# Attention on eight cores: every second block of key rows comes to the mixtures by DMA

### Which function is being tuned?

```python
x = L0_attn_hidden_states                       # (1, 8192, 2048), float32
mask = (i % 10 == 0) & (j >= i) & (j < i + 10)
q, k, v = heads(x @ wq + bq), heads(x @ wk + bk), heads(x @ wv + bv)
scores = einsum('bhqd,bhkd->bhqk', q, k) / sqrt(128) * mask
ctx = softmax(scores) @ v
x = layernorm(x + ctx @ wo + bo)
x = layernorm(x + ffn(x))                       # Hadamard, 8-bit rows, ternary w_up, relu^2, w_down
```

### What does the change do?

Windows 1, 3, 5, 7, 9 and 11 are no longer turned. Their plain rows are loaded from `xw` in device memory by SyncE's queue straight into `xws[1]`, 80 rows of 8 KB. Even windows are turned as before, and go to `xws[0]`. A load into `xws[1]` waits until the mixture two windows earlier has been computed, and takes its place in SyncE's order between the loads of `xwt` and the first of `wv`. `mix(w)` of an odd window waits for that load. Ring slots of odd windows come free after their scores. The mathematics is unchanged.

```diff
@@ sync_prog
             def keys(w):
                 if w >= 7:
-                    sp.wait_ge(p_at.sem, p_at["xt", w - 7, 3])
+                    sp.wait_ge(p_at.sem, p_at["s", w - 7] if w % 2 == 0
+                               else p_at["xt", w - 7, 3])
                     sp.wait_ge(v_x.sem, v_x["wr", w - 7])
...
-            for w in range(NWIN):
+            def plain(w):
+                if w == 1:
+                    sp.wait_ge(p_at.sem, p_at["w", 31])
+                else:
+                    sp.wait_ge(p_at.sem, p_at["g", w - 2, 3])
+                d_xn.dma(sp.dma_start(out=xws[1][0:KW, :],
+                                      in_=xw_d[w * KW:(w + 1) * KW, :]), w)
+
+            for w in range(7):
                 keys(w)
-            for i, w in ((32, 7), (33, 9), (34, 10), (35, 12)):
+            plain(1)
+            keys(7)
+            keys(8)
+            keys(9)
+            plain(3)
+            keys(10)
+            keys(11)
+            plain(5)
+            keys(12)
+            plain(7)
+            for i, w in ((32, 6), (33, 8), (34, 10), (35, 12)):
                 sp.wait_ge(p_at.sem, p_at["xt", w, 3])
-                sp.wait_ge(v_x.sem, v_x["wr", w])
+                sp.wait_ge(v_x.sem, v_x["wr", min(w + 1, NWIN - 1)])
                 weight(i)
+                if w in (8, 10):
+                    plain(w + 1)
@@ tensor_prog
             def mix(w):
-                te.wait_ge(a_at.sem, a_at["xt", w, 3])
+                if w % 2 == 0:
+                    te.wait_ge(a_at.sem, a_at["xt", w, 3])
+                else:
+                    te.wait_ge(d_xn.sem, d_xn[w])
...
             scores(0)
             turn(0)
-            turn(1)
             scores(1)
...
-                    if 2 <= w + 1 < NWIN:
+                    if w % 2:
                         turn(w + 1)
```

More of the change, by code:

```diff
@@ L309, in build_program @@
         d_xt = [sig(f"d_xt{i}") for i in range(7)]
+        d_xn = sig("d_xn")
         d_r = [sig(f"d_r{i}") for i in range(13)]
```

### What does the profiler show before the change?

The page is one execution under the profiler, slowest core; times in us unless marked ns, Lnnn a source line. Parts: engine busy times, 40 slices in busy tenths (PEclk is TensorE's granted clock), DMA queues, the critical chain, the costliest instruction groups (busy, mean ns, idle before and its releaser), DMA issues.

```text
span 1248.6 us, 16398 instructions; the slowest of 8 cores (1225.4 to 1248.6 us)
## 1 busy us (share of the span) xinstructions
PE 1088.4 (87%) x5700; PEld 632.2 (51%) x5743; DVE 680.5 (55%) x911; ACT 569.0 (46%) x731; POOL 106.7 (9%) x195
## 2 busy tenths in 40 slices
PE   4678989999898997898299999989798899989995
PEld 1224988999888632334144444444343344543442
DVE  2334333666630331588544455598665699936454
ACT  0001432335420331699788876568536511257531
POOL 1010010011110001011011111000001100001000
PEclk9898878889899998999599999999998999998998
DMA  9999999678999999586399998664125651177124
GB/s 289 330 341 335 338 338 304 196 252 265 305 324 335 343 334 351 163 295 229 127 328 335 333 342 282 254 247 186 34 80 217 228 204 47 43 268 263 34 102 169
DMA packets 46722, 305.60 MB, mean 245 GB/s; under 512 B 5448, under 2 KB 5704, under 8 KB 19912
## 3 DMA queue, kind: packets, MB, share of 16 engines
q0 software_dynamic: 27504, 191.38, 45.2%
q1 hardware_dynamic: 19138, 113.17, 26.4%
HBM read 287.43 MB, written 17.63 MB: 244 GB/s over the span
## 4 chain that ended last, share of the span: by engine, by line
PE 44%; DMA 25%; DVE 14%; issue 8%; ACT 4%; SPq 2%; another core or an unknown queue 1%; DVEq 0%; ACTq 0%; POOL 0%; POOLq 0%
PE pb L979 13%; DMA mem<-wdn 10%; PE pb L932 6%; PE pb L948 5%; DMA mem<-wk_t 4%; DMA mem<-wq 4%; PE pb L791 3%; PE pb L698 3%; PE pb L811 3%; DMA mem<-wo 3%; DMA mem<-xr 3%; PE pb L744 2%; SPq L469 2%; PE pb L678 2%; PE pb L632 2%
## 5 line engine op out<-in xcount | busy, mean ns | idle before, releaser
L979 PE MATMUL pb<-mem 128*128 128x512 fp8e4 x1024 | 224.5, 382 | 6.9 <-ACT mem L1638 4.3
L932 PE MATMUL pb<-mem 128*128 128x512 bf16 x1001 | 227.0, 382 | 1.4 <-issue 0.2
L1015 DVE TENSOR_REDUCE mem<-mem 128x1 f32<-128x1792 f32 x64 | 128.6, 2016 | 150.6 <-DMA mem<-xr 150.6
L979 PEld LDWEIGHTS pb<-mem 128*128 128x128 bf16 x1024 | 100.3, 98 | 129.2 <-issue 10.9
L932 PEld LDWEIGHTS pb<-mem 128*128 128x128 fp8e4 x1024 | 100.7, 99 | 120.8 <-issue 3.7
L1638 ACT ACTIVATE mem<-mem 128x2048 fp8e4<-128x2048 f32 x64 | 126.6, 1992 | 64.7 <-DVE mem L1207 57.4
L1618 ACT ACTIVATE mem<-mem 128x2048 f32<-128x2048 f32 (+1 forms) x64 | 121.7, 1903 | 38.8 <-DMA mem<-wdn 23.3
L948 PE MATMUL pb<-mem 128*128 128x512 bf16 x501 | 119.6, 389 | 20.3 <-DVE mem L1337 16.9
L632 PE MATMUL pb<-mem 128*104 128x512 f32 x128 | 69.0, 690 | 41.3 <-DMA mem<-wq 41.3
L1335 DVE CAST mem<-mem 128x512 bf16<-128x512 f32 x64 | 28.0, 437 | 126.8 <-ACT mem L1743 120.5
L948 PEld LDWEIGHTS pb<-mem 128*128 128x128 bf16 x512 | 50.0, 100 | 86.8 <-issue 32.6
(11 more groups left out here) (159 smaller groups left out, 1255.9 us busy)
## 6 DMA issues: line engine op xcount, KB each, us to landing
mem<-wdn POOLq DMA_DIRECT2D x61, 1024.0 KB, 7.1
mem<-wup POOLq DMA_DIRECT2D x57, 1024.0 KB, 16.7
mem<-xr POOLq DMA_DIRECT2D x64, 896.0 KB, 12.6
mem<-wq SPq DMA_DIRECT2D x16, 1024.0 KB, 42.1
mem<-wk_t SPq DMA_DIRECT2D x16, 1024.0 KB, 27.3
mem<-wv SPq DMA_DIRECT2D x16, 1024.0 KB, 18.4
mem<-wo SPq DMA_DIRECT2D x16, 1024.0 KB, 25.5
mem<-xw_t SPq DMA_DIRECT2D x13, 640.0 KB, 9.1
```

The lines of the kernel that those rows point to most:

```text
L932: mm = te.matmul(pb[b][:, :], upr[m % 3][:, c0:c0 + 128], xq[h][:, cc * 512:(cc + 1) * 512], start=(cc == 0), stop=(cc == NCH - 1))
L979: mm = te.matmul(pb[b][:, :], hq[t][:, fc * 128:(fc + 1) * 128], dn[q % 2][fc // 16][:, c0:c0 + 512], start=(fc == 0), stop=(fc == NFCH - 1))
L1015: v_x.up(ve.tensor_reduce(xpart[:, j:j + 1], slots[k][:, 0:XRW], AXL.X, AX.add), ("x", j))
```

### How long did it take before?

| what | value |
|---|---|
| median of 3 runs | 1245.18 us (1245.01 to 1246.34) |
| the profiled execution's own time | 1250.18 us |
| its span, slowest core (core 6) | 1248.6 us |
| PE busy | 1088.4 us, 87% of the span |
| DVE busy | 680.5 us, 55% |
| ACT busy | 569.0 us, 46% |
| DMA moved | 305.60 MB, mean 245 GB/s |

### What was predicted before the run?

TensorE was taken to bound until about 270 us, then `xr` transfers behind VectorE's sums, then `wv` and `wo` transfers. Terms -4 -2 +2.5 and perhaps +1 gave about -3 us: 1242.5 us, range 1235 to 1250 us.

### Faster or slower?

Run time went up by 0.79%.

The changed kernel takes 1255.94 us (median of 4 runs, the lowest 1252.48 us) against 1245.1 us before. The ratio is 1.0079, with a 95% interval of 1.0056 to 1.0101: slower by 0.8%, some 10 us. (One of the four runs, 1320.85 us, fell in a disturbed state of one die and is left out of the ratio.) The profiled execution took 1255.68 us, and its slowest core, core 3, has a span of 1254.1 us.

The account below looks back on a forecast made before the run.

Parts of the forecast that it names:

- The change removes about 12.6 us of TensorE time: Window stage: six of thirteen turns go, 96 of 208 transposes, 6/13 of 27.2 us, with their ScalarE copies; less lies on the path.
- -4 us for two turns ahead of the third batch's scores: Before the third batch's scores two turns go, about 4 us, and VectorE's steps behind them start that much earlier.
- -2 us for a late one: Later in the window stage, one late turn saves about 2 us; the other turns mostly make TensorE wait longer.
- The loads cost about 12.4 us of all DMA engines: Six added loads of 655 KB, 3.9 MB, at some 315 to 320 GB/s for a full DMA share.
- The new loads fit into the DMA idle time, but slow the `xr` transfers by some 2 to 3 us: From 200 to 290 us, 21 us of DMA idle time hold the loads; the `xr` slowdown enters the sum as +2.5 us.
- The last two loads: perhaps +1 us of late transfer: They fall where the DMA share is already 1.01, about 4 us of transfer; perhaps 1 us reaches stage O's end.
- The strongest way to the other side: DMA bounds up to the last `wo` row, early idle time stays unused, window 11's load stalls mixture 11: 1251 us.
- TensorE sets the pace up to about 270 us: From 203 to about 270 us TensorE is busy all the time; after that VectorE's sums, waiting for `xr`, carry the chain.

### Why was the prediction wrong?

The forecast was 1242.5 us, within 1235 to 1250 us, and the time was 1255.94 us: a gain of some 3 us was forecast and a loss of some 10 us measured, outside the range.

**The main cause.** The six added loads, 3.9 MB per core, share the DMA engines with the `xr` transfers that pace the second half of the window stage. VectorE takes its softmax steps and its sums of `xr` in one fixed order, so a later `xr` tile is a later softmax, a later ScalarE step and a later mixture. With five of the six loads, and the mixtures' waits for them, left out of the changed kernel, stage O (the multiplication by `wo`) ended at 474.6 us and not at 489.1 us, as means of the 8 cores: 14.5 us sooner. In the kernel before, with all turns kept and nothing but SyncE waiting for them, the six loads alone moved the same point from 481.4 us to 493.3 us, 11.9 us; mixtures of 80 rows in both. The turns left out, with one of the six loads kept, moved it from 480.4 us to 474.6 us, 5.8 us the other way. The changed kernel lost 8.7 us at that point and 10 us in all.

**The change removes about 12.6 us of TensorE time.** That held as a count (112 transposes are left of 208), and the prediction rightly did not take all of it as gain. TensorE was mostly waiting at the next wait for ScalarE instead. With the turns out and one load left the kernel gained 0.47%, about 6 us, with an interval of 1.5 to 10 us. The forecast had -4 us for two turns ahead of the third batch's scores and -2 us for a late one. In the changed kernel itself the first part was lost at once: on core 0 the sums ahead of the third batch's softmax began at 254.95 us, and at 254.05 us before, since VectorE had waited 7.42 us in front of them for an `xr` transfer of 12.37 us.

**The loads cost about 12.4 us of all DMA engines.** The size is right. (Of the two rates behind it, 265/0.83 gives 319 GB/s and 246/0.79 gives 311 GB/s, not 315 to 320; that moves the 12.4 us by 0.2 us.) Six loads cost 11.9 us at the end of stage O in the kernel with all turns. The Trainium skill says in "DMA: Bandwidth & Descriptors", section "Issuing engines are not separate DMA queues", that transfers run on the same 16 engines and interleave, whichever engine issued them. The trace agrees: with the loads added on SyncE's queue to the kernel with all turns and 80-row mixtures, the median of GpSimd's `xr` transfers from issue to landing rose from 11.9 to 13.5 us, as a mean of the cores.

**The new loads fit into the DMA idle time, but slow the `xr` transfers by some 2 to 3 us.** This is the step that failed. VectorE's waits for `xr` rose by 11.8 us, from 144.7 to 156.5 us, and not by 2 to 3; with five of the loads left out they were 146.2 us. The DMA share from 200 to 290 us did rise, from 0.82 to 0.92, but it was 0.91 with one load too. With all turns kept, six loads raised it from 0.85 to 0.91, some 5 of the 90 us. The idle time was not spare room for them. The reading that fits is this: `xr` has three buffers, and they come free only when VectorE has summed a tile, so the share is low while VectorE does something else, and a load then hinders nobody. A load that overlaps a transfer for which VectorE is waiting delays the whole order, and the idle time comes back later. On core 0 before, the share was 0.94 from 241 to 254 us, where VectorE summed tiles and waited for them, and 0.74 from 256 to 263 us, where it took window sums and a softmax. From 316 to 324 us it was 0.98 before and 0.75 after, where GpSimd had waited 8.84 us for VectorE to free a buffer. Not all idle time is of this kind: the share was 0.84 from 264 to 283 us, where VectorE did wait for `xr`.

**The last two loads: perhaps +1 us of late transfer.** Too small for the window stage. Mixture 11 waited 3.6 to 5.5 us for its rows on each of the 8 cores. With window 11 turned again stage V (the multiplication by `wv`) began 5.7 us sooner, and 3.3 us of that remained after stage O. One load less is in it too, which by an estimate is about 2 us (11.9 / 6). That leaves little over 1 us for the wait itself there, as forecast, but less than the error of the means.

**What the prediction didn't have.** A TensorE that waits gets a lower clock. On core 0, after 5.8 and 7.2 us of idle time, two mixtures took 10.0 and 10.1 us, where the last two mixtures before took 7.31 us without a wait in front. The mean granted clock from 290 to 350 us fell from 0.95 to 0.84 over the cores, and TensorE's saved time was partly given back in this way. "TensorE: Matmul & The Clock Gate" of the Trainium skill, section "What's actually happening", has two levels of this clock, 1.2 and 2.4 GHz, set by how busy the engine has been; the granted clocks of 0.50 and 1.00 in these traces agree. No run isolates the share of the clock in the loss.

**The strongest way to the other side** was DMA as the bound, with the early idle time unused because buffers come free at VectorE's pace, and a stall at mixture 11. The bound and the stall showed, and it gave the right sign. It was priced at half of the 12.4 us, 1251 us, and the price should have been higher and the main case. The chain of before had no TensorE in it from 270 to 329 us on its slowest core, but VectorE and `xr` transfers of 10 to 12 us:

```profile
265.09 4.49 PE pb L744 x32
...
278.93 11.71 DMA mem<-xr
...
299.11 10.23 DMA mem<-xr
...
312.01 9.71 DMA mem<-xr
...
329.11 5.88 PE pb L744 x32
```

That was core 6, at a clock of 0.81 when the stage began. The prediction's step that TensorE sets the pace up to about 270 us was read there, and the other cores differ both ways: at a clock of 1.00 the chain left TensorE for the `xr` transfers at 253.8 us on core 0, and only at about 302 us on core 3.

Open is how the rest divides between the clock, the wait of window 11 and chance. The gain of 5.8 us and the cost of 11.9 us give a loss of 6.1 us at the end of stage O, and the changed kernel has 8.7 us. Over cores 0 to 5, for the gain and the changed kernel, it is 8.5 us against 12.7 us. Each difference is good to 1.3 to 3 us. Part of the 11.9 us may also be the 80-row mixtures, which run longer after a wait than those with 128 rows.

### What carries over to other kernels?

Before work is moved from an engine to DMA, look at whose transfers the chain waits for in that stretch. If it is the ones that another engine waits for, do not take a mean DMA share of 0.7 or 0.8 as spare room: price the new bytes at full rate, here 12.4 us for 3.9 MB (11.9 us measured), against what the engine's time is worth on the chain, here 6 of 12.6 us. Compare stage ends over all cores, and look at each core's granted clock, since the slowest core of one run may have been slow for another reason.

### What did the runs show of the hardware?

Mixtures that read 80 partitions took as long as those with 128 when TensorE had not waited: 3.84 us for 32 matmuls in both. After a wait they stayed longer at the lower clock. In the kernel before, the first mixture after a wait of 2.9 to 3.8 us took 3.81 to 6.30 us (five cases on five cores, from 256 us on). With the rows as the only edit, it took 5.54 to 7.17 us after waits of 2.9 to 4.2 us (eight cases on seven cores). Of the changed kernel, pairs of mixtures with 128 rows took 8.8 to 10.1 us after waits of 5.7 to 8.5 us on every core. With 80 rows, and the added loads going where no mixture reads, they took 13.99 or 14.00 us after waits of 6.3 to 8.4 us. In the kernel before with 80 rows the mean clock from 290 to 350 us was 0.90 against 0.95. So at like waits fewer rows went with a longer time at the lower clock. Why is not shown.
